# Causal attention in units of one head pair over two sequences, with f32r projections of 512 columns

## What was changed

Work now goes through groups of two sequences. A unit is one head pair (for values: 128 tokens and eight heads) over 512 columns, in f32r: a high and a low half of each operand, three products added in one bank. Units are made two rounds ahead, so that six instead of twelve open the stage; a round is one head pair with two sequences. The weights and the contexts of the first group are loaded during the autocorrelation and split by GpSimd at the end of its part of the ternary feed-forward; the later groups are split by ScalarE and GpSimd between rounds. The output projection is cut into four blocks of nine matmuls per group, two in each of two rounds, in the bank of the heads; those of the last group stand behind the loop. Four instead of eight expert weights are fetched early, and the next four at the start of the expert stage.

```diff
-    k.raw["e1"], k.raw_in["e1"] = [k.sb(f"e1_raw{j}", [P, 2, 512], F32, k.layer1) for j in range(8)], k.sem("e1_raw")
+    k.raw["e1"], k.raw_in["e1"] = [k.sb(f"e1_raw{j}", [P, 2, 512], F32, k.layer1) for j in range(4)], k.sem("e1_raw")
...
+    projected = ("L1_WK", "L1_WV", "L1_WQ")
+    k.causal_high, k.causal_low = ({n: k.sb(f"{n}_{half}", [P, 1024], F32R, k.attention1) for n in projected} for half in ("high", "low"))
+    k.ctx_high, k.ctx_low = ([k.sb(f"ca_ctx_{half}{j}", [P, 2 * L], F32R, k.attention1) for j in range(2)] for half in ("high", "low"))
+    k.causal_ctx, k.ctx_split_tick = k.sb("ca_ctxT", [P, B, L], F32, k.attention1), k.sb("ca_split_tick", [P, 1], F32, k.attention1)
+    k.causal_raw = {n: k.sb("w_" + n, [P, 1024], F32, k.layer0) for n in projected}
+    k.causal_loaded, k.causal_high_r = k.sem("causal_loaded"), k.sem("causal_high")
...
-                with sp.Fori(0, TURNS) as i:
+                for i in range(TURNS):
                     for s in range(S):
                         n = i * S + s
                         sp.wait_ge(done, n + 1)
-                        sp.dma_start(ctx[s][:], k.d["ctx"][bass.ds(n, 1)].rearrange("b (t p) d -> p (b t) d", p=P)).then_inc(ctx_in[s], 16)
-                        sp.dma_start(ctxT[s][:], k.d["ctxT"][bass.ds(n, 1)].rearrange("b d l -> (b d) l")).then_inc(ctx_in[s], 16)
+                        sp.dma_start(ctx[s][:], k.d["ctx"][n].rearrange("(t p) d -> p t d", p=P)).then_inc(ctx_in[s], 16)
+                        sp.dma_start(ctxT[s][:], k.d["ctxT"][n]).then_inc(ctx_in[s], 16)
+                    if i == 0:
+                        for n in k.causal_raw:
+                            sp.dma_start(k.causal_raw[n][:], k.d[n]).then_inc(k.causal_loaded, 16)
+                        sp.dma_start(k.causal_ctx[:], k.d["ctxT"].rearrange("b d l -> d b l")).then_inc(k.causal_loaded, 16)
                 load_later(k, sp)
...
                 order.close()
+                split_for_causal(k)
...
+def split_for_causal(k):
+
+    pool, raw, high, low = k.nc.gpsimd, k.causal_raw, k.causal_high, k.causal_low
+    pool.wait_ge(k.causal_loaded, 16 * (len(raw) + 1))
+    for n in raw:
+        pool.tensor_copy(high[n][:], raw[n][:])
+    pool.tensor_copy(k.ctx_high[0][:], flat(k.causal_ctx[:, 0:2, :]))
+    ins = pool.tensor_copy(k.ctx_split_tick[:], k.w["eps"][:, 0:1])
+    ins.then_inc(k.causal_high_r, 1)
+    pool.wait_ge(k.causal_high_r, 1)
+    for n in raw:
+        pool.tensor_tensor(low[n][:], raw[n][:], high[n][:].bitcast(F32), ALU.subtract)
+    pool.tensor_tensor(k.ctx_low[0][:], flat(k.causal_ctx[:, 0:2, :]), k.ctx_high[0][:].bitcast(F32), ALU.subtract)
...
+    GROUPS, N, T = B // 2, 2 * L, 4
     U = B * PAIRS
-    DOUBLES, PER, LAG = U // 2, PAIRS // 2, 2
-    NPR, NSM = 6, 4
+    DOUBLES, LAG, AHEAD = U // 2, 2, 2
+    NPR, NSM, NQ, NH, NBAR = 6, 4, AHEAD + 1, PAIRS + 1, 4
...
+    ctxT, ch, cl = k.causal_ctx, k.ctx_high, k.ctx_low
+    wh, wl = k.causal_high, k.causal_low
...
-        norm_and_transpose(k, xnT, k.x, True, (ctxT, ctx_in))
+        norm_and_transpose(k, xnT, k.x)
...
-        q, kk, val, heads = (sb(n, s, 2) for n, s in (("q", [P, PAIRS, L]), ("k", [P, PAIRS, L]), ("v", [P, T2, H * D]), ("heads", [P, PAIRS, L])))
-        bar_f, bar = one("bar_f", [P, 3 * P]), sb("bar", [P, 3 * P], 2)
+        q, kk, val, heads = sb("q", [P, N], NQ), sb("k", [P, N], NQ), sb("v", [P, T, 512], 2), sb("heads", [P, N], NH)
+        xh, xl = sb("x_high", [P, N], 2, F32R), sb("x_low", [P, N], 2, F32R)
+        bar_f, bar = one("bar_f", [P, 3 * P]), sb("bar", [P, 3 * P], NBAR)
...
-        Q_UNIT, K_UNIT, V_UNIT, Y_UNIT, THROUGH_V, THROUGH_O = "q", "k", "v", "y", "through_v", "through_o"
+        high_r, first_low, low_r = sem("high"), sem("first_low"), sem("low")
+
+        Q_UNIT, K_UNIT, V_UNIT, THROUGH_V, THROUGH_O = "q", "k", "v", "through_v", "through_o"
+        start_up = [(K_UNIT, 0, 0), (K_UNIT, 1, 0), (V_UNIT, 0, 0), (V_UNIT, 0, 1), (Q_UNIT, 0, 0), (Q_UNIT, 1, 0)]
+        OPENING = (4, 7, 5, 6, 2, 3)
+        OPENED = len(start_up)
...
         plan = {}
-        start_up = [(kind, 0, j) for j in range(4) for kind in (Q_UNIT, K_UNIT)] + [(V_UNIT, 0, j) for j in range(4)]
         for d in range(DOUBLES + LAG + 1):
-            s, j = d // PER, d % PER
-            plan[d] = [(Q_UNIT, s + 1, j), (K_UNIT, s + 1, j), (V_UNIT, s + 1, j)] if s + 1 < B else []
-            if d == 0:
+            plan[d] = []
+            if d + AHEAD < DOUBLES:
+                plan[d] = [(Q_UNIT, d + AHEAD, 0), (K_UNIT, d + AHEAD, 0), (V_UNIT, (d + 2) // 4, (d + 2) % 4)]
+            if d == 2:
                 plan[d].append((THROUGH_V, 0, 0))
-            if d == 1:
+            if d == 3:
                 plan[d].append((THROUGH_O, 0, 0))
...
+        y_first = lambda g: (g + 1) * PAIRS + LAG
+
+        def quarters(d):
+            for g in range(GROUPS - 1):
+                if 0 <= d - y_first(g) < 2:
+                    return [(g, 2 * (d - y_first(g)) + j) for j in range(2)]
+            return []
+
+        def unit_at(u):
+            d, i = divmod(u, 2)
+            return d, d // PAIRS, d % PAIRS, i
...
+                def lows(dst, src, high, count):
+                    pool.wait_ge(high_r, count)
+                    nc.gpsimd.tensor_tensor(dst[:], src, as_f32(high[:]), ALU.subtract).then_inc(low_r, 1)
...
+                    if i == 1 and g + 1 < GROUPS and p == 2:
+                        lows(xl[(g + 1) % 2], flat(xnT[:, (g + 1) * T:(g + 2) * T, :]), xh[(g + 1) % 2], 2 * g + 2)
+                    if i == 1 and g + 1 < GROUPS and p == 3:
+                        lows(cl[(g + 1) % 2], flat(ctxT[:, 2 * g + 2:2 * g + 4, :]), ch[(g + 1) % 2], 2 * g + 3)
+                    for j, s in enumerate((2 * g - 2, 2 * g - 1)):
+                        if i == 1 and g >= 1 and d == y_first(g - 1) + j:
+                            next_rstd(s)
...
+                def joined(g, n, bank):
+                    i, t = divmod(n, T2)
+                    v.wait_ge(y_ps, g * T + (n + 1 if g == GROUPS - 1 else n // 2 * 2 + 2))
+                    xs = k.x[:, (2 * g + i) * T2 + t, :]
+                    nc.vector.tensor_tensor(xs, xs, bank, ALU.add).then_inc(y_ev, 1)
...
-                if kind == Q_UNIT and s >= 1:
-                    act.wait_ge(shift_r, 2)
-                    act.wait_ge(unit_ps, place[unit] + 1)
-                    for c in range(2):
-                        ins = nc.scalar.activation(q[s % 2][:, 2 * j + c, :], bank_of(unit)[:, c * L:(c + 1) * L], ACT.Identity, bias=scaled_bias[:, 2 * j + c:2 * j + c + 1], scale=SCALE)
-                    ins.then_inc(unit_ev, 1)
+                kind, d, j = unit
+                if kind not in (Q_UNIT, K_UNIT, V_UNIT):
+                    return
+                act.wait_ge(unit_ps, place[unit] + 1)
+                if kind == Q_UNIT:
+                    act.wait_ge(shift_r, 1)
+                    p = d % PAIRS
+                    nc.scalar.activation(q[d % NQ][:], bank_of(unit)[:], ACT.Identity, bias=scaled_bias[:, p:p + 1], scale=SCALE).then_inc(unit_ev, 1)
                 elif kind == K_UNIT:
-                    act.wait_ge(unit_ps, place[unit] + 1)
-                    for c in range(2):
-                        ins = nc.scalar.activation(kk[s % 2][:, 2 * j + c, :], bank_of(unit)[:, c * L:(c + 1) * L], ACT.Identity, bias=w["L1_bK"][:, 2 * j + c:2 * j + c + 1])
-                    ins.then_inc(evicted(unit, open_kv), 1)
-                elif kind == V_UNIT:
-                    t, c = j % 2, j // 2
-                    act.wait_ge(unit_ps, place[unit] + 1)
-                    nc.scalar.copy(val[s % 2][:, t, c * 512:(c + 1) * 512], bank_of(unit)[:]).then_inc(evicted(unit, open_kv), 1)
+                    p = d % PAIRS
+                    nc.scalar.activation(kk[d % NQ][:], bank_of(unit)[:], ACT.Identity, bias=w["L1_bK"][:, p:p + 1]).then_inc(evicted(unit, open_kv), 1)
+                else:
+                    nc.scalar.copy(val[d % 2][:, j, :], bank_of(unit)[:]).then_inc(evicted(unit, open_kv), 1)
...
+                nc.scalar.copy(xh[0][:], flat(xnT[:, 0:T, :])).then_inc(high_r, 1)
+                for unit in start_up[:4]:
                     scalar_unit(act, unit)
...
+                    g = d // PAIRS + 1
+                    if g < GROUPS and d % PAIRS == 1:
+                        nc.scalar.copy(xh[g % 2][:], flat(xnT[:, g * T:(g + 1) * T, :])).then_inc(high_r, 1)
+                    if g < GROUPS and d % PAIRS == 2:
+                        nc.scalar.copy(ch[g % 2][:], flat(ctxT[:, 2 * g:2 * g + 2, :])).then_inc(high_r, 1)
...
                 if kind in (Q_UNIT, K_UNIT):
-                    wt = w["L1_WQ" if kind == Q_UNIT else "L1_WK"]
-                    src = flat(xnT[:, s * T2:(s + 1) * T2, :]) if kind == Q_UNIT else ctxT[:, s, :]
-                    for c in range(2):
```

(177 more changed lines are left out.)

83 lines of the change are left out of this document (32 added, 51 removed).

## What the kernel has to compute

```python
x = x + _L0_xattn_ref(_layernorm(x), ctx_1024, ctx_1024, ...)
x = x + _L0_ffn_ref(_layernorm(x), ...)              # ternary feed-forward
x = x + _L1_xattn_ref(_layernorm(x), ctx_1024, ctx_1024, ..., _lenS2)
x = x + _L1_ffn_ref(_layernorm(x), ...)              # 8 experts, top 4
...
def _L1_xattn_ref(queries, keys, values, WQ, bQ, WK, bK, WV, bV, WO, bO, source_seq_len):
    Q = jnp.einsum('bsd,hdk->bhsk', queries, WQ) + bQ[None, :, None, :]
    K = jnp.einsum('btd,hdk->bhtk', keys, WK) + bK[None, :, None, :]
    V = jnp.einsum('btd,hdv->bhtv', values, WV) + bV[None, :, None, :]
    scores = jnp.einsum('bhsk,bhtk->bhst', Q, K) / math.sqrt(Q.shape[-1])
    allowed = causal_ok[None, None, :, :] & pad_ok[:, None, None, :]
    attn = jax.nn.softmax(jnp.where(allowed, scores, NEG), axis=-1)
    heads = jnp.einsum('bhst,bhtv->bhsv', attn, V)
    return heads.transpose(0, 2, 1, 3).reshape(Bq, Sq, -1) @ WO + bO
```

## The kernel as it stood

| what | value |
|---|---|
| time, median of 3 runs | 1383.72 us (1383.22 to 1383.97) |
| profiled execution | 1385.68 us, span 1383.9 us |
| PE / PEld busy | 1112.4 us (80%) / 814.9 us (59%) |
| DVE busy | 996.0 us (72%) |
| ACT / POOL busy | 656.6 us (47%) / 656.6 us (47%) |
| mean granted TensorE clock | 0.903 |

### One profiled run, no edit

How to read it: one execution, slowest core, us unless ns; L and a number is a source line. 1 busy time by engine, 2 the same in 40 slices (tenths; PEclk the granted TensorE clock), 3 DMA queues, 4 the chain that set the end, 5 groups by cost and what they waited for, 6 DMA issues and landing times. The chain is left out here.

```text
span 1383.9 us, 20663 instructions
## 1 busy us (share of the span) xinstructions
PE 1112.4 (80%) x6684; PEld 814.9 (59%) x6684; DVE 996.0 (72%) x2652; ACT 656.6 (47%) x1498; POOL 656.6 (47%) x812
## 2 busy tenths in 40 slices
PE   3783479999999779999945776745888768899997
PEld 3561256777777567888833443533454456788886
DVE  3547746676767569999866674366788569999987
ACT  1334646666666343444443444234566554344543
POOL 1211026677777678666633223541121178466664
PEclk9886779999999979999967998957999968899999
DMA  5170000000000001111115330016552021111112
GB/s 149 35 241 0 5 28 1 1 1 2 1 1 1 1 8 54 49 51 46 46 33 178 108 87 1 1 34 143 127 127 51 2 61 61 42 31 43 39 36 64
DMA packets 51118, 68.93 MB, mean 50 GB/s; under 512 B 9107, under 2 KB 33504, under 8 KB 50199
## 3 DMA queue, kind: packets, MB, share of 16 engines
q1 hardware_dynamic: 49671, 67.36, 17.0%
q10 hardware_dynamic: 1344, 0.30, 0.1%
HBM read 53.17 MB, written 14.17 MB: 49 GB/s over the span
## 5 line engine op out<-in xcount | busy, mean ns | idle before, releaser
L1268 POOL CAST e_h_high<-e_h 128x512 fp32r<-128x512 f32 x288 | 258.2, 926 | 134.3 <-ACT e_h L1439 131.5
L1334 DVE TENSOR_TENSOR e_h_low<-e_h,e_h_high 128x512 fp32r<-128x512 f32 x288 | 253.2, 936 | 21.8 <-POOL e_h_high L1268 13.5
L1439 ACT ACTIVATE e_h<-bank,w_L_b 128x512 f32<-128x512 f32 x160 | 108.6, 690 | 117.7 <-PE bank L1463 117.6
L2114 ACT ACTIVATE L_prob<-bank 128x512 f32<-128x512 f32 x192 | 111.1, 601 | 87.5 <-PE bank L2248 70.8
L2026 DVE TENSOR_REDUCE L_nmax<-bank 128x2 f32<-128x512 f32 x192 | 125.0, 679 | 35.3 <-PE bank L2232 35.3
L1061 ACT ACTIVATE ca_prob<-ca_sm,ca_mx 128x128 f32<-128x128 f32 (+1 forms) x256 | 113.6, 448 | 59.7 <-DVE ca_mx L974 59.6
L912 POOL TENSOR_SCALAR ca_prob<-ca_prob,ca_rden 128x128 f32<-128x128 f32 x128 | 78.0, 610 | 101.1 <-DVE ca_rden L984 101.1
L1439 ACT ACTIVATE e_h<-bank 128x512 f32<-128x512 f32 x128 | 76.4, 599 | 100.3 <-PE bank L1463 93.0
L1461 PE MATMUL bank<-e_x_high,e_first_high 128*128 128x512 f32 x288 | 116.9, 406 | 2.6 <-ACT e_h L1439 2.6
L913 POOL TENSOR_SCALAR ca_prob<-ca_prob,ca_rden 128x256 f32<-128x256 f32 x128 | 118.9, 929 | 0.0
L1462 PE MATMUL bank<-e_x_low,e_first_high 128*128 128x512 f32 x288 | 116.1, 403 | 0.0
(11 more groups left out here) (363 smaller groups left out, 2403.9 us busy)
## 6 DMA issues: line engine op xcount, KB each, us to landing
e_gate_row<-e_gate_rows SPq DMA_DIRECT2D x64, 256.0 KB, 3.1
L_rows_of_pairs<-L_parts SPq DMA_DIRECT2D x96, 128.0 KB, 1.9
L_qs<-L_rows_of_pairs SPq DMA_DIRECT2D x16, 384.0 KB, 5.0
L_ks<-L_rows_of_pairs SPq DMA_DIRECT2D x16, 384.0 KB, 6.5
e_raw<-in_L_W SPq DMA_DIRECT2D x20, 256.0 KB, 3.1
e_raw<-in_L_up_w SPq DMA_DIRECT2D x8, 256.0 KB, 6.4
e_raw<-in_L_down_w SPq DMA_DIRECT2D x8, 256.0 KB, 6.3
L_ctxT<-in_ctxT SPq DMA_DIRECT2D x2, 768.0 KB, 5.2
```

The lines of the kernel that those rows point to most:

```text
L1268: nc.gpsimd.tensor_copy(h_high[n % 2][:, c, :], h[n % 2][:, c, :]).then_inc(high_r, 1)
L1334: nc.vector.tensor_tensor(h_low[n % 2][:, c, :], h[n % 2][:, c, :], as_f32(h_high[n % 2][:, c, :]), ALU.subtract).then_inc(low_r, 1)
L1439: nc.scalar.activation(h[n % 2][:, c, :], k.bank[UPS[(4 * n + c) % NU]][:], act_fn, bias=w["L3_b1"][:, u:u + 1] if bias else 0.0).then_inc ...
```

## Timing with the edit

The kernel now needs 0.7% less time.

| | before | after |
|---|---|---|
| median | 1383.47 us (1383.04 to 1383.97, 4 runs) | 1373.69 us (1371.67 to 1376.36, 4 runs) |
| ratio to before | | 0.993, 95% interval 0.9913 to 0.9948 |
| span of the profiled execution | 1383.9 us | 1374.6 us |
| mean granted TensorE clock | 0.903 | 0.901 |

What follows compares the result with a forecast made beforehand. The prediction took TensorE's own work to bound the causal rounds. Rounds -25 and +4, opening -13, output projection +4, late expert weights +3 and waits +3 summed to -24 us, or 1360 us, range 1346 to 1374.

Steps and rivals of the forecast that it cites:

- in the causal rounds TensorE's own work sets the pace, and what a round sheds there comes off the end: Causal rounds: TensorE bounds them until POOL (71% of the stretch) stops it; about 0.9 us saved a round, 25 us over 28.
- The busy share of 59.47 us in 60: Causal rounds between 291 and 351 us before the change: TensorE busy 59.47 of 60 us, POOL 42.51, VectorE 40.95.
- The size of a unit: Causal projections: a unit takes TensorE 0.96 us in f32 and 0.67 in f32r, three matmuls of 0.22 us each.
- The opening: Start of causal attention to first transposes: 35 us falls to some 22, 13 less, with six units instead of twelve.
- the fix-up units moved two rounds later: Opening of causal attention: moving these units later was counted, with six units instead of twelve, in the 13 us saved.
- the slower rival: Causal projections: an f32r matmul holds TensorE 406 ns, 90 units cost 22 us more, ending near 1403 us; chance of slower 0.06.
- The four late expert weights: Expert stage: the experts wait for four weights loaded late, costing 3 us.
- The longer output projection: Behind the causal loop: the longer output projection costs about 4 us.
- the two extra rounds with units: Causal rounds: two more rounds now carry units, which takes 4 us back.
- 3 us of waits: Causal rounds: waits in a tighter round with the output blocks in the bank of the heads cost 3 us.
- The split on GpSimd in the ternary stage: Ternary stage: the splitting on POOL (GpSimd) should hide.

## Review

### Why the gain was less than half of the forecast

**The main cause.** The step that failed is "in the causal rounds TensorE's own work sets the pace, and what a round sheds there comes off the end", with 0.9 us to shed. A plain round went from 7.6 to 7.15 us, half of that, and the 24 rounds behind the opening gave 5.2 us where 0.9 each would be 21.6. Two limits stood in the way, only 0.17 us apart:

- TensorE's own work in a round is 6.97 us, since an f32r unit costs it 0.80 to 0.90 us there and not 0.67.
- A loop over three engines is 7.14 us long: query unit, scores, VectorE's mask and maximum, ScalarE's exponentials and evictions, and back to the next query unit through the PSUM bank that the value eviction frees. In the changed kernel it was this loop that set the round.

Neither limit alone explains the shortfall. With one product in three left out, so that a unit cost 0.57 to 0.66 us, about the price of the forecast, the round stayed at 7.04 us and the kernel at a ratio of 0.9913, only 0.17% under the change itself. With all three products and ScalarE's value eviction moved ahead of the second item's exponentials, so that the loop no longer ended there, the round fell to TensorE's own 6.99 us and the ratio to 0.9891, a gain of 15 us. With both, the round was 6.45 us and the ratio 0.9777, a gain of 31 us. So in the changed kernel the loop by itself holds back some 5 us, and the price of the units keeps TensorE's work (6.99 us) 0.29 us a round above the forecast's 6.7 us (7.6 less 0.9), some 8 us in 28 rounds; both are estimates, from these ratios and rounds. The busy share of 59.47 us in 60 was right, but the loop had the same length. In the trace before, one round (all engines, in order of time):

```profile
233.28 1.13 PE L1089 MATMUL bank<-e_xn,w_L_WQ 128*128 128x256 f32 x4 [0.16 <-ACT ca_v L1048]
...
235.31 0.29 DVE L970 CUSTOM_DVE_ANT_0 ca_sm<-bank,ca_bar 128x128 f32<-128x128 f32 x1 [0.99 <-PE bank L1129]
...
236.85 0.40 ACT L1061 ACTIVATE ca_prob<-ca_sm,ca_mx 128x128 f32<-128x128 f32 x1 [1.51 <-DVE ca_mx L974]
...
240.21 0.57 ACT L1048 COPY ca_v<-bank 128x512 f32<-128x512 f32 x1
...
240.83 0.92 PE L1089 MATMUL bank<-e_xn,w_L_WQ 128*128 128x256 f32 x3
```

From query unit to query unit it is 7.55 us, and the value eviction ends at 240.78, just before the next query unit: the loop already closed there, and the waits of 0.16 to 0.21 us in front of the query unit, in every second plain round, said so. From this round to the 7.14 us of the changed kernel the loop lost 0.41 us: 0.16 by a shorter query unit, 0.10 in VectorE's mask and maximum (1.54 to 1.44), and 0.15 on ScalarE, where one key eviction of 0.67 us stands for two that took 0.81. What TensorE shed in the key and value units lay outside the loop.

The Trainium skill (Perfetto Trace Analysis, Optimization Strategy) tells the reader to look for "the same gap repeating" on the engine that should be saturated, which can mean that the next tile finds no free buffer. The traces agree as far as they go: the gap was 0.16 to 0.21 us in every second plain round before and 0.17 or more in the plain rounds after, and each time TensorE waited for the value eviction to free the one bank that the projections of the rounds share. That a second bank would close it was not tested.

**The size of a unit.** The forecast priced an f32 unit by its place in a round (0.96 us) and an f32r unit by matmuls back to back (0.22 us each, 0.67 a unit). In a round an f32r unit held TensorE for 0.90, 0.87 and 0.80 us (query, key, value). Computing each unit twice showed both parts: 0.23 us a matmul, about 0.17 us a unit at its edges. The edges are there in f32 too: back to back an f32 unit takes 0.86 us, and back to back an f32r unit 0.70. So a unit saves about 0.16 us, three save 0.5 us a round and not 0.9. By this estimate, even with no loop, 28 rounds would have given some 14 us, not 25; with the eviction moved, plain rounds gave 0.6 us each. The Trainium skill (FP8 and Floating Point Precision, TensorE Precision Notes) says that true fp32 takes four passes through the array. The trace agrees: 0.86 us for one f32 product against 0.23 for one f32r product of the same 512 columns, a factor of 3.7, of which three products leave little.

**The opening.** The forecast took 13 us off the opening, with "the fix-up units moved two rounds later" counted as gone. (The two fix-up units multiply the context shift by WV and by WO; the output projection adds the result as a correction.) The first transposes did come 15.6 us sooner, but up to the fifth round only 4.6 us were left. The fix-up units still lay on the path, and the first one cost more: it is now 32 matmul records, two for each half of the weights, and holds TensorE from 212.48 to 218.07 us, 5.6 us where it took 3.1 before, most of it at a granted clock of 0.50 in both kernels. With both fix-up units left out the kernel took 1364.78 us, a ratio of 0.9851, 11 us less than with them.

**What was right.** A matmul of 0.22 us (0.23 measured), where the slower rival had taken the mean duration of 406 ns for its cost; the opening up to the first transposes, 19.8 us where 22 were expected; the direction; and that the kernel is not slower through f32r, whose units are worth 12 us: with f32 units in the new structure the ratio is 1.0016.

**Small terms.** The four late expert weights were given 3 us; from the last output projection to the end both traces take 897.4 us. The longer output projection and the two extra rounds with units were given 4 us each; the last rounds came out 0.8 us shorter. Rounds with output blocks gained nothing. Before, one block made its round 11.45 us and the round behind it 8.07 (from query unit to query unit), 4.3 us more than two plain rounds. After, two rounds of 12.12 us and the two behind them of 8.03 and 7.32 are 11 us more than four plain ones, 5.5 us a block. Over the six blocks of the 24 rounds that is some 6 us (behind the last two blocks no round was longer), where 3 us of waits had been allowed for. The split on GpSimd in the ternary stage was to hide, and the stage behind it began 1.4 us later (below).

That the time, 1373.69 us, still falls just inside the forecast's range of 1346 to 1374 is luck: the costs at the end of the stage and in the experts, for which 11 us were set aside, did not come, and made up for part of what the rounds and the opening failed to give.

### What to carry to other kernels

When an engine is 99% busy and still shows the same small wait round after round, follow that wait around to where it began: if the chain has the round's length, the engine's own work and the chain must both get shorter, and an eviction earlier in another engine's order may be worth more than fewer matmuls. Price old and new work in the same surroundings, both in the round or both back to back. Work moved out of an opening is saved only if the place that it moves to has room.

### What was not expected of the hardware

A VectorE instruction can take far longer beside a GpSimd instruction, and its wait then shows as its own duration and not as idle time. In the ternary stage the same conversion to bf16 on VectorE, before:

```profile
124.82 0.42 DVE L545 TENSOR_SCALAR tf_xq<-tf_xn 128x512 bf16<-128x512 f32 x1
```

and after, with GpSimd's split beside it (all engines, in order of time):

```profile
124.68 2.34 POOL L866 TENSOR_TENSOR L_WQ_low<-w_L_WQ,L_WQ_high 128x1024 fp32r<-128x1024 f32 x1
125.11 2.20 DVE L556 TENSOR_SCALAR tf_xq<-tf_xn 128x512 bf16<-128x512 f32 x1
```

It took 2.20 us in place of 0.42, and ended at 127.31, behind the GpSimd subtraction's 127.02. The two operations on four numbers at 117.50 and 118.26 us took 0.85 and 1.07 us beside GpSimd's casts, where they took 0.20 and 0.22. Other VectorE operations kept their time: those that read PSUM their 0.75 us, and a maximum over 2048 columns that began beside GpSimd's last subtraction 2.27 us, 2.28 before. The causal projections then began 1.4 us later than before. No run took the split away, so that the 1.4 us are all its doing is read from these rows and not tested.

The same happened inside the loop of the causal rounds, where GpSimd splits the next group's contexts (after, all engines):

```profile
302.09 1.28 POOL L945 TENSOR_TENSOR ca_ctx_low<-ca_ctxT,ca_ctx_high 128x512 fp32r<-128x512 f32 x1
...
302.36 1.07 DVE L1017 TENSOR_SCALAR ca_mx<-ca_mx 128x4 f32<-128x4 f32 x1
...
304.97 0.50 PE L1152 MATMUL bank<-ca_x_high,L_WQ_high 128*128 128x512 f32 x1 [1.06 <-ACT ca_v L1100]
```

VectorE's maximum, 0.17 us in a plain round, took 1.07 and ended at 303.43, just behind the subtraction's 303.37. The exponentials waited for it, the value eviction came late, and the next query unit waited 1.06 us in place of 0.17. This is the round of 8.03 us behind the output blocks; the rows repeat at 370 us. The Trainium skill (SBUF — State Buffer, SBUF: two separate sides) states that some VectorE instructions, those in a two-port mode or with two SBUF inputs against a GpSimd instruction that reads SBUF, share a pair of ports with GpSimd, which one instruction holds to its end while the other "fully blocks". The end times of these rows agree; which mode a VectorE instruction ran in, no trace shows.
